# Inverse transform in four classes of 256 points, scans fed by the two products, attention jobs in earlier rounds

### What is the reference?

```python
xn = layernorm(x)
k, v, q = (fft(xn @ W.T + b) for W, b in ((Wk, bk), (Wv, bv), (Wq, bq)))
kv = cumsum(k * v, axis=1)                    # over the tokens
queried = kv * conj(q)
queried = queried / (1e-09 + norm(queried))   # over the features
attn = real(ifft(queried)) / sqrt(1024)
h = relu(s0 * (concat([xn, -xn]) @ sign(k0))) * 2    # 2048 -> 4096
h = relu(s1 * (h @ sign(k1))) * 2                    # 4096 -> 4096
ffn = s2 * (h @ sign(k2))                            # 4096 -> 1024
out = x + attn + ffn
```

### What does the change do?

The features are put in a fixed order on the host, in all inputs and the output, so that a feature e, its mirror D - e, and the features half a period from both stand in four blocks of 256. The inverse makes an even and an odd part of 256 points for each half: cosines from the real parts, sines from the imaginary ones. A matmul is then 256 or 257 columns wide instead of 512, and one of a single row is added for the frequency 512. The recombination is an add, a subtract and the scaling of four columns in each attention job. The scans take the two products as their two data operands, so that the add and the subtract ahead of them go. Jobs 0 to 3 of tiles 0 to 2 are put into rounds 2, 3, 5 and 6 of the first layer of the next tile; those of tile 3 into its last double round. The part tiles are loaded at other places accordingly, and those of the last tile have eight buffers.

```diff
@@ inverse (TensorE) @@
-                for x in range(4):
-                    mb, ri = 2 * eo + x // 2, x % 2
-                    at = mb * D + ri * 512 + tci * 128
-                    mm = te.matmul(pair[:, eo * 512:(eo + 1) * 512], z_t[t % 2][:, at:at + 128],
-                                   sG[:, (2 * mb + ri) * 512:(2 * mb + ri + 1) * 512],
-                                   start=(x == 0), stop=(x == 3))
+                edge = 257 if eo == 0 else 256
+                for ri, lo, hi in ((0, 0, edge), (1, edge, 512)):
+                    for mb in (2 * eo, 2 * eo + 1):
+                        at = mb * D + ri * 512 + tci * 128
+                        g0 = (2 * mb + ri) * 512
+                        mm = te.matmul(pair[:, eo * 512 + lo:eo * 512 + hi], z_t[t % 2][:, at:at + 128],
+                                       sG[:, g0 + lo:g0 + hi], start=(ri == 0 and mb == 2 * eo),
+                                       stop=(eo == 1 and mb == 3) or (eo == 0 and ri == 1 and mb == 1),
+                                       skip_group_check=True)
+                if eo == 0:
+                    at = 512 + tci * 128
+                    te.matmul(pair[:, 0:257], z_t[t % 2][0:1, at:at + 128], sG[0:1, 512:512 + 257],
+                              start=False, stop=True, skip_group_check=True)
@@ elementwise (VectorE) @@
+            if mb == 0:
+                v.wait_ge(s_dve, nv)
+                own(v.tensor_copy(y[ROW0, REAL], u[ROW0, IMAG]))
+                own(v.memset(y[ROW0, IMAG], 0.0))
+                v.wait_ge(s_dve, nv)
+                a1 = a3 = own(v.memset(u[ROW0, IMAG], 0.0))
             v.wait_ge(s_dve, a1)
-            own(v.tensor_sub(w[:, REAL], u[:, REAL], u[:, IMAG]))
+            own(v.tensor_tensor_scan(w[:, REAL], u[:, REAL], u[:, IMAG],
+                                     carry[:, 2 * mb:2 * mb + 1], op0=OP.add, op1=OP.subtract))
             v.wait_ge(s_dve, a3)
-            own(v.tensor_add(w[:, IMAG], y[:, REAL], y[:, IMAG]))
-            v.wait_ge(s_dve, nv)
-            if mb == 0:
-                own(v.tensor_copy(w[ROW0, :], u[ROW0, :]))
-                v.wait_ge(s_dve, nv)
-            for h, part in enumerate((REAL, IMAG)):
-                own(v.tensor_tensor_scan(w[:, part], ones_t[:], w[:, part],
-                                         carry[:, 2 * mb + h:2 * mb + h + 1], op0=OP.mult, op1=OP.add))
+            own(v.tensor_tensor_scan(w[:, IMAG], y[:, REAL], y[:, IMAG],
+                                     carry[:, 2 * mb + 1:2 * mb + 2], op0=OP.add, op1=OP.add))
@@ add_attention (VectorE) @@
+            if 8 * t + job:
+                v.wait_ge(s_pad, 8 * t + job)
+            p4 = pt[:].rearrange("p (e h c) -> p e h c", e=2, h=2)
+            o4 = parts[:].rearrange("p (e h c) -> p e h c", e=2, h=2)
+            own(v.tensor_add(o4[:, :, 0], p4[:, :, 0], p4[:, :, 1]))
+            own(v.tensor_sub(o4[:, :, 1], p4[:, :, 0], p4[:, :, 1]))
+            v.wait_ge(s_dve, nv)
+            own(v.tensor_scalar(parts[:].rearrange("p (b c) -> p b c", b=4)[:, :, 0],
+                                pt[:].rearrange("p (b c) -> p b c", b=4)[:, :, 0],
+                                math.sqrt(2.0), None, op0=OP.mult))
+            v.wait_ge(s_dve, nv)
+            pt = parts
@@ order of the jobs (VectorE) @@
+FIRST_JOBS = (2, 3, 5, 6)
...
+            elif t == NT - 1:
+                for job in range(2):
+                    add_attention(t, job)
...
+            if t == NT - 1 and not nxt:
+                for job in range(2, 4):
+                    add_attention(t, job)
...
-            jobs = (2 * n, 2 * n + 1) if t < NT - 1 else ((), (2, 3), (), ())[n]
-            after = () if t < NT - 1 else ((0, 1), (4, 5), (6, 7), ())[n]
+            jobs = ((), (4,), (5,), (7,))[n] if t < NT - 1 else ((), (5,), (), ())[n]
+            after = ((), (), (6,), ())[n] if t < NT - 1 else ((4,), (6,), (7,), ())[n]
...
                 round_first(r, t, x)
+                if t and x in FIRST_JOBS:
+                    add_attention(t - 1, FIRST_JOBS.index(x))
```

More of the change, by code:

```diff
@@ L281, with feature_order @@
 assert _u == len(SECOND)
+def feature_order():
+    k = np.arange(1, 256)
+    return np.concatenate([[0], k, [256], D - k, [D // 2], D // 2 + k, [768], D // 2 - k])
 def host_consts():
@@ L292, in host_consts @@
         trig[eo, :, 256:] = -np.sin(2 * np.pi * e * m / D)
-        g = np.stack([2 * c * np.cos(2 * np.pi * e * m / D).T, -2 * c * np.sin(2 * np.pi * e * m / D).T])
+        h = np.arange(256)[:, None]
+        g = np.zeros((2, 256, 512))
+        g[0, :, :256] = 2 * c * np.cos(2 * np.pi * h * m / D).T
+        g[1, :, 256:] = -2 * c * np.sin(2 * np.pi * h * m / D).T
         if eo == 0:
             trig[0, :, 256] = (-1.0) ** np.arange(512)
-            g[0, 0] = c
-            g[1, 0] = c * (-1.0) ** np.arange(512)
+            g[0, :, 256] = 2 * c * np.cos(np.pi * m[0] / 2)
+            g[0, 0] /= 2
+            g[1, 0] = 0.0
+            g[1, 0, :257] = c * (-1.0) ** np.arange(257)
+        else:
+            g[1, :, 256] = -2 * c * np.sin(np.pi * m[0] / 2)
+        g[:, :, 0] *= math.sqrt(0.5)
+        g[:, :, 256] *= math.sqrt(0.5)
         for h in range(2):
@@ L476, in build_nc @@
                 *[(40 + 2 * i, f"kv{i}", [128, D], BF16, 2) for i in range(2)],
-                (44, "ones", [128, TST], BF16, 1),
                 (48, "z1", [128, NMB * D], BF16, 8),
@@ L518, in build_nc @@
                 *[(64 + 4 * i, f"xa{8 + i}", [128, D], F32, 4) for i in range(2)],
-                (88, "part0", [128, D], BF16, 2),
+                (88, "part0", [128, D], BF16, 2), (90, "parts_l", [128, D], BF16, 2),
                 *[(92 + 4 * i, f"xa{i}", [128, D], F32, 4) for i in range(2)],
@@ L524, in build_nc @@
                 (184, "op0", [128, 5 * 2048], F16, 20), (204, "part1", [128, D], BF16, 2))
+    lk = layout("k",
+                *[(32 + 2 * i, f"part3_{4 + i}", [128, D], BF16, 2) for i in range(4)],
+                *[(136 + 2 * i, f"part3_{i}", [128, D], BF16, 2) for i in range(4)],
+                (152, "parts_d", [128, D], BF16, 2), (200, "parts_f", [128, D], BF16, 2))
     lh = layout("h",
@@ L543, in build_nc @@
     eo_t = [lc[f"eo{i}"] for i in range(4)]
-    squares, ones_t, sG, xn_t = lc["squares"], lc["ones"], lc["sG"], lc["xn_t"]
+    squares, sG, xn_t = lc["squares"], lc["sG"], lc["xn_t"]
     ring = [ld[f"ring{i}"] for i in range(RING)]
@@ L557, in build_nc, with parts_of @@
     xa, part_b = [lg[f"xa{i}"] for i in range(14)], [lg["part0"], lg["part1"]]
+    part3 = [lk[f"part3_{i}"] for i in range(8)]
+    def parts_of(t, job):
+        return lk["parts_d"] if t == NT - 1 else lk["parts_f"] if job < 4 else lg["parts_l"]
     din, d_a, d_b = ([lh[f"{n}{i}"] for i in range(2)] for n in ("din", "da", "db"))
@@ L1477, in _ @@
                 statistics(ln_own(1))
-        own(v.memset(ones_t[:], 1.0))
         v.wait_ge(s_ev, CH_CARRY + 1)
@@ L1687, in add_attention @@
             x = xa_of(t, a, i)
-            o, pt = xa[x], part_b[job % 2]
+            o, pt, parts = xa[x], part_b[job % 2] if t < NT - 1 else part3[job], parts_of(t, job)
             at = 8 * t + 4 * (i // 2) + 2 * a + i % 2
@@ L1693, in add_attention @@
                 own(v.tensor_tensor(o[:], o[:], xa[y][:], op=OP.add))
-            v.wait_ge(s_pr[job % 2], 16 * (4 * t + job // 2 + 1))
-            v.wait_ge(s_dve, nv)
+            if t < NT - 1:
+                v.wait_ge(s_pr[job % 2], 16 * (4 * t + job // 2 + 1))
+            else:
+                for i in range(2):
+                    v.wait_ge(s_pr[i], 16 * 4 * NT)
+            v.wait_ge(s_dve, nv)
+            if 8 * t + job:
[10 more added lines that the diff above has]
+            pt = parts
             for h in range(2):
@@ L1908, in round_last @@
             operand(t, n, "P7")
+            if n == 0:
+                v.wait_ge(s_pad, 8 * t + 4)
             v.wait_ge(s_dve, nv)
@@ L1953, in _ @@
                 v.wait_ge(s_root, 1)
-                own(v.tensor_scalar(inv, S_t[:], 1024.0 * math.sqrt(2.0), 1e-9, op0=OP.mult, op1=OP.add))
+                own(v.tensor_scalar(inv, S_t[:], 2048.0, 1e-9, op0=OP.mult, op1=OP.add))
                 v.wait_ge(s_dve, nv)
@@ L2108, in load_part @@
         def load_part(t, job):
-            if job >= 2:
+            if job >= 2 and t < NT - 1:
                 g.wait_ge(s_pad, 8 * t + job - 1)
-            g.dma_start(part_b[job % 2][:],
+            g.dma_start((part_b[job % 2] if t < NT - 1 else part3[job])[:],
                         partial_dram.ap()[rows_of(t, job // 4, job % 4), :]).then_inc(s_pr[job % 2], 16)
@@ L2145, in before_last @@
                     load_xa(t, job)
-            for job in range(2):
-                load_part(t, job)
-            if t == NT - 1:
+                for job in range(2):
+                    load_part(t, job)
+            else:
                 load_operands(t, 1)
@@ L2185, in _ @@
                 before_last(t - 1)
```

(25 more changed lines are left out.)

### What does the profiler show before the change?

One profiled execution on the slowest core, in us unless ns is written; L12 is line 12 of the kernel. 1 busy time (PEld: TensorE's weight loads), 2 busy tenths in 40 slices (PEclk: granted clock), 3 DMA queues, 4 the chain that ended last, 5 costly groups with the idle time before them and its releaser, 6 DMA issues.

```text
span 2869.4 us, 51489 instructions; the slowest of 8 cores (2851.0 to 2869.4 us)
## 1 busy us (share of the span) xinstructions
PE 2765.4 (96%) x17505; PEld 1698.2 (59%) x17544; DVE 2080.2 (72%) x3088; ACT 983.3 (34%) x1306; POOL 386.7 (13%) x548
## 2 busy tenths in 40 slices
PE   7988999999999999999999999999999999999999
PEld 3433444433444444446888854488888445888864
DVE  7678899887588886786675677756667686575668
ACT  6658999866211112411111133111112421111111
POOL 6311222211122221000000000000001000000100
PEclk9999999999999999999999999999999999999999
DMA  9697898755498986377565554765555467555577
GB/s 292 195 237 226 266 264 251 230 174 159 165 276 274 273 269 225 97 264 253 165 193 170 174 180 148 268 224 168 182 166 180 136 231 246 168 182 179 187 256 263
DMA packets 210589, 606.34 MB, mean 211 GB/s; under 512 B 53920, under 2 KB 55968, under 8 KB 204704
## 3 DMA queue, kind: packets, MB, share of 16 engines
q1 hardware_dynamic: 143360, 333.54, 38.5%
q0 software_dynamic: 63232, 255.89, 27.0%
q10 hardware_dynamic: 3744, 13.63, 1.5%
HBM read 445.69 MB, written 148.90 MB: 207 GB/s over the span
## 4 chain that ended last, share of the span: by engine, by line
PE 83%; DMA 6%; DVE 4%; issue 3%; ACT 3%; DVEq 0%; ACTq 0%; POOL 0%; SPq 0%; POOLq 0%
PE pd L995 34%; PE pd L981 13%; PE pd L973 13%; PE pd L1005 11%; PE pd L874 7%; PE pd L769 3%; DMA ring<-w2c 2%; PE pd L929 2%; DMA raw<-kraw 1%; PE pd L790 1%; DMA r1d<-stage 1%; ACT w8s L1107 1%; ACT proj L1102 1%; DMA ring<-w1c 1%; DVE kv L1515 1%
## 5 line engine op out<-in xcount | busy, mean ns | idle before, releaser
L1262 ACT ACTIVATE snap<-pd,s_scales 128x512 f32<-128x512 f32 x588 | 403.2, 687 | 1650.0 <-PE pd L995 834.4
L995 PE MATMUL pd<-jitP,ring 128*128 128x256 f16 x5376 | 598.7, 274 | 10.1 <-DMA ring<-w1c 6.8
L995 PEld LDWEIGHTS pd<-jitP,ring 128*128 128x128 fp8e4 x5376 | 527.9, 98 | 74.1 <-issue 11.1
L995 PE MATMUL pd<-r0P,ring 128*128 128x256 f16 x4032 | 447.7, 273 | 0.1
L995 PEld LDWEIGHTS pd<-r0P,ring 128*128 128x128 fp8e4 x4032 | 394.2, 98 | 47.2 <-issue 1.0
L1005 PE MATMUL pd<-ring,op 128*128 128x512 fp8e4 x1792 | 390.9, 380 | 10.0 <-DMA ring<-w2c 8.3
L981 PE MATMUL pd<-r0P,ring 128*128 128x512 f16 x1792 | 386.9, 379 | 0.0
L1005 PEld LDWEIGHTS pd<-ring,op 128*128 128x128 f16 x1792 | 174.9, 98 | 225.1 <-issue 17.4
L981 PEld LDWEIGHTS pd<-r0P,ring 128*128 128x128 fp8e4 x1792 | 175.3, 98 | 211.4
L973 PE MATMUL pd<-xr,ring 128*128 128x512 f16 x1024 | 234.5, 381 | 3.2 <-ACT squares L1216 3.2
L973 PE MATMUL pd<-xcP,ring 128*128 128x512 f16 x768 | 181.3, 378 | 12.1 <-ACT snap L1262 9.1
(11 more groups left out here) (192 smaller groups left out, 3101.8 us busy)
## 6 DMA issues: line engine op xcount, KB each, us to landing
ring<-w1c SPq DMA_DIRECT2D x182, 512.0 KB, 4.4
ring<-w1d SPq DMA_DIRECT2D x168, 512.0 KB, 3.9
ring<-w2c SPq DMA_DIRECT2D x112, 512.0 KB, 5.4
r1d<-stage POOLq DMA_DIRECT2D x128, 256.0 KB, 4.5
op<-r1d POOLq DMA_DIRECT2D x16, 2048.0 KB, 11.4
raw<-kraw POOLq DMA_DIRECT2D x56, 512.0 KB, 6.7
din<-w1c POOLq DMA_DIRECT2D x28, 1024.0 KB, 8.6
xring<-x_extra SPq DMA_DIRECT2D x32, 512.0 KB, 7.5
```

The costliest lines, as they stand in the source:

```text
L995: mm = te.matmul(bank[:, mi * 256:(mi + 1) * 256], w[:, at:at + 128], rhs, start=(prod in OPENS and kt == 0 and mi == 0), stop=(prod in (" ...
L1262: sc.activation(snap[i][q][:], banks[0][q], AF.Copy, scale=scale).then_inc(s_snap, 1)
```

### What were the times without the change?

| what | value |
|---|---|
| time, median of 3 runs | 2900.74 us (2881.46 to 3240.17) |
| the profiled execution's own time | 2871.16 us |
| its span on the slowest core | 2869.4 us (cores 2851.0 to 2869.4) |
| TensorE busy | 2765.4 us, 96% of the span |
| VectorE busy | 2080.2 us, 72% |
| ScalarE busy | 983.3 us, 34% |
| chain that ended last | TensorE 83%, DMA 6%, VectorE 4%, issue 3%, ScalarE 3% |

### What happened to the run time?

The kernel now needs 1.7% more time.

The kernel after takes 2942.80 us (median of 4 runs, 2930.37 to 3265.49) against 2898.29 us before (median of 4 runs): ratio 1.0172, 95% interval 1.0121 to 1.0224. Each median takes in one run in the slow state of the chip, with a lower granted clock; the ratio is of the fast runs, and by it the loss is some 50 us. The profiled execution took 2930.37 us, its slowest core 2928.6 us.

A forecast was written before the change was run, and what follows sets the result against it. TensorE was taken to pace the projection and inverse-transform stage, ScalarE close behind. 15 us won less 4 and 2 us lost gave net 9 us against fast times of 2871 to 2901 us: 2874 us, between 2842 and 2900.

The forecast's parts named there:

- 6 us of losses behind it: After the projection stage: 4 us lost over twelve first-layer rounds and about 2 us in the final double round.
- a little overfill: First-layer rounds: a 4 us job against about 3.5 us of idle VectorE a round, 4 us lost over twelve rounds.
- 2 us, for its VectorE work: Final double round, which takes four jobs of the last tile: about 2 us lost.
- The recombination: Attention jobs: two adds and a small scaling return to VectorE, about 1 us in each of 32 jobs.
- The gain in front: Projection and inverse-transform stage: shorter inverses take about 24 us off TensorE, 15 us of it counted as won.
- the 27 us counted off VectorE: Scans: an add and a subtract of about 0.42 us go in each of 32 blocks, about 27 us of VectorE.
- The way to the other side: Twelve first-layer rounds each stall TensorE 4 us, ScalarE holds the first stage: 2941 us; chance 0.04 for over 2% slower.
- the 8 us in the latter: Last term of 2885 + 48 + 8 = 2941 us for the slower side; the prediction names no place for it.

### Why was the prediction wrong?

The prediction was 2874 us, between 2842 and 2900, for 2942.80 us measured, 1.72% above before. It set a gain of 15 us in the projection stage against 6 us of losses behind it. The largest loss was sized nine times too small, two others were not seen, and the gain was too large.

**The main cause is the moved attention jobs.** With all jobs put back in their old rounds, and the new inverse, scans and recombination kept, the kernel took 2895.79 us, 1.0039 of before (1.0014 to 1.0065): of the 1.72% lost, about 1.3 points are the places of the jobs and of their loads. The first-layer stages of tiles 1 to 3 went from 99 us to 109.6, 110.8 and 111.7 us with the change, and to 99 us again with the jobs put back. Place and length act together: with the jobs left where the change put them, but without the recombination's 1.1 us in each, the kernel took 2896.21 us (one run), and those stages 105.1 to 105.5 us. No kernel tried was faster than the kernel before.

**The step that failed: mean idle time was taken for slack.** I had divided VectorE's idle time ahead of two groups, 112.3 us, by 32 rounds, got 3.5 us a round, and set it against a job of 4 us: a little overfill, 4 us in twelve rounds (by these numbers 12 x 0.5 = 6 us). It was 35 us. The job's length was right (4.18 us). The idle time is not one gap: in the trace before, none of it stood where the job was put, and 2.33 and 0.95 us stood later in the round, where VectorE waits for matmuls. At the end of a round, where the job stands, the chain to TensorE runs through the next operation of VectorE: it frees the buffer that ScalarE needs to empty the bank that TensorE writes next. The slack there is 4.18 - 1.79 = 2.39 us. Two runs bear that number out: with the job cut to 3.03 us by leaving out the recombination, TensorE's stalls were 0.65 us, so 2.38 us of slack; with three jobs a stage in halves of at most 2.37 us the first-layer stages took 98.9 to 99.0 us, the same as without jobs. The Trainium skill says on its page "TensorE: Matmul & The Clock Gate", section "Architectural detail: the array is 16× 32×32, not 1× 128×128", that VectorE and ScalarE are strict FIFO. The trace agrees: the operation that ScalarE waited for started at 1174.22 us, right as the job ahead of it ended, and ScalarE had been idle for 3.58 us.

**Not seen: a place where slack was already used.** The round behind the fourth job begins with two subtracts of 1.22 us for the last layer's operands. Together with the job they stalled TensorE for 4.26 us, in each of three stages. 3 x 1.8 + 4.26 us are 9.7 of the 10.7 us that the first of these stages lost. The rest is about what the clock cost: behind the 4.26 us stall eight matmuls took 3.23 us instead of 1.89 us, at a mean granted clock of 0.56. On the slowest core the stalls of all three stages come to 29 us and the slower matmuls behind them to 5.6 us.

**Not seen: the loads.** For the last double round I had 2 us, for its VectorE work. Its stage lost 11.2 us, and through DMA: eight loads of 256 KB for the jobs were issued ahead of a store, which landed after 35.5 instead of 30.0 us and held a buffer of VectorE. The VectorE work that I had meant came out one stage later: TensorE waited 5.5 us in the last layer of the last tile for an operand that stood behind the four jobs, and that stage lost 6.5 us. Without the recombination the double stage still took 362.2 us; with the loads behind the stores it took 350.8 us, against 350.3 us before, though the last layer behind it then took 111.0 us, where it was 105.7 us with the change.

**The recombination** was sized right, 1.1 us a job, and I let it cost nothing in the last layers. It does cost there: with the jobs put back the last layers took 102.3 to 106.0 us, instead of 96.9 to 99.2 us before; and with it left out the last tile's took 97.9 us instead of 105.7 us. In the last layers TensorE then waited 14.5 us for VectorE on the slowest core (1.6 us before), and 14.9 us for weights (8.3 us before). For tiles 0 to 2 that the recombination is the cause is argued: no run had the jobs put back without it.

**The gain in front** was put at 15 of 24 us and came to 3.4 us. By the durations TensorE lost 17 us rather than 24, since an inverse went to 1.19 us and not 1.0 us; and TensorE does not set that stage's pace. Waits for ScalarE's projections doubled (15.3 to 31.6 us on one core), and cutting the inverse by another 0.76 us each, 24 us by the durations, left the stage at 416 us. What the 27 us counted off VectorE did by themselves no run shows. I had seen TensorE's waits end on ScalarE and still said that TensorE set the pace, and counted more than half of the gain. Busy shares of 96% and 93% of a stretch do not say how much can be won. What does set the pace there stays open: ScalarE is what the waits name, but with the change it too was busy for only 53.24 of the 60 us.

The way to the other side that I had written, twelve stalls of 4 us and 2941 us, met the time by luck: the stalls were 1.8 us and 4.3 us, 29 us in all, and the clock, DMA and the last layers made up the rest. The sums were loose as well: 2874 us counts from 2883 us and 2941 us from 2885 us, and no run or row gives the 8 us in the latter. Neither decides anything against a loss of some 50 us.

### What carries over to other kernels?

Before work is moved to an engine that looks idle, find the next operation behind the place where it will stand, and how late that operation may be before the bounding engine stops; the mean idle time does not tell it (here 3.5 us a round, with 2.39 us of slack at the place). The single gaps in the trace come closer (2.33 us). Work cut to fit that slack was free here, and the same work in one piece was not. A load issued early can do harm as well as one issued late (5.5 us on a store here): look at what stands behind it in the queue, above all a store that frees a buffer.

### What did the hardware show?

A matmul with a single row as its contraction, 257 columns wide, took 0.21 us from its start to the start of the next, where those of 128 rows and 256 columns took 0.11 us. Its weight load (0.09 us) began together with it, at 386.75 us, and the next one together with the matmul behind it, at 386.96 us; the load of the first matmul of the inverse began 0.22 us ahead of it. The four matmuls ahead took 0.53 us up to its start, not 4 x 0.11 us. An inverse took 1.19 us, and eight matmuls of 0.11 us are 0.88 us: the ninth cost as much as three.

Where TensorE had stood for 4.26 us, its mean granted clock in the next 3.2 us was 0.56, near the lower of its two levels (1.2 and 2.4 GHz), and eight matmuls took 3.23 us instead of 1.89 us; before the stall and behind this stretch it was 1.00.

In the profiled execution of the changed kernel two cores of one die had a mean granted clock of 0.81 from 320 to 440 us, below the upper of the two levels, with TensorE busy for 120.00 us, and did 488 matmuls there; the other six cores, at 0.99 to 1.00, were busy for 112 to 114 us and did 540 to 557. From 260 to 320 us TensorE had been busy on core 3 for 55.06 of 60 us at 0.94. On these two cores the projection stage took 424.9 and 428.6 us, against 412.0 to 416.2 us on the other six, so part of what that execution lost on its slowest core is put down to the clock; the medians of the table of stages depend on it less. Why these two cores and not the others stays open.
